# Three root operations of a language model layer made one, gathers straight from the ids, and the router norm's subtract and scale on GpSimd

## The diff under test

The two adjacent statistics tiles mv2 and mv3 become halves of one tile, and the three roots of norm 2, rms and norm 3 become one `pow` on six numbers a partition, run once a step in GpSimd's slot 0, whether or not all three groups are there. The subtract and scale of norm 3 move from VectorE's slot 2 to GpSimd's slot 1. The gathers take their addresses from the tile of all ids; the copy into idx goes. The router norm's task and rms's waits are adapted. The root of the first norm stays as it was.

```diff
-            "st3": (9, -3), "xn3": (2, -4), "g1": (10, -4), "g2": (0, -5), "g3": (1, -5), "r1": (5, -5),
+            "st3": (9, -3), "g1": (10, -4), "g2": (0, -5), "g3": (1, -5), "r1": (5, -5),
             "r2": (6, -5)}
-POOL_PLAN = {"SO": (1, -3), "VL": (0, 0), "rms": (1, -3), "scatter": (7, -5), "R2": (11, 3), "XL": (5, 2), "R1": (7, 3),
-             "gather": (2, 4), "R3": (10, -3), "H0": (8, 3), "PW": (10, 4), "X3L": (4, -4)}
...
+def upto(groups, per):
+
+    return per * max(0, min(groups, NG))
...
-        mhalf = sb("mhalf", [P, GB], F32)
+        mhalf = sb("mhalf", [P, 3, GB], F32)
...
-        idx = sb("idx", [P, 3, GB], I32)
...
-        mv2 = sb("mv2", [P, GB, 2], F32)
-        mv3 = sb("mv3", [P, GB, 2], F32)
+        mvs = sb("mvs", [P, 2, GB, 2], F32)
+        mv2, mv3 = mvs[:, 0], mvs[:, 1]
+        var = sb("var", [P, 3, GB], F32)
+        rs = sb("rs", [P, 3, GB], F32)
         bst2 = sb("bst2", [P, GB, 6], F32)
         bst3 = sb("bst3", [P, GB, 6], F32)
         rs1 = sb("rs1", [P, 2, GB], F32)
-        rs2 = sb("rs2", [P, 2, GB], F32)
-        rs3 = sb("rs3", [P, 2, GB], F32)
         nb2 = sb("nb2", [P, 2, GB], F32)
-        rms = sb("rms", [P, 2, GB], F32)
...
+            setup(pool.memset(mvs[:, :, :, :], 1.0))
+            setup(pool.memset(sumsq[:, :], 1.0))
+            setup(pool.memset(var[:, :, :], 1.0))
...
-            def norm_terms(rs, mv, bias, at, off, mv_set, v_set, rs_set, b_set):
-
-                apart(pool, mv_set, at.val(off, GB, GB))
-                pool.tensor_scalar(rs[:, 0, :], mv[:, :, 1], 1.0, 1e-5, ALU.mult, ALU.add).then_inc(v_set, 1)
-                pool.tensor_scalar(bias[:, 0, :], mv[:, :, 0], -1.0, 0.0, ALU.mult, ALU.add).then_inc(b_set, 1)
-                ge(pool, v_set, at.val(off, 1, 1))
-                pool.tensor_tensor(rs[:, 1, :], rs[:, 0, :], mhalf[:, :], ALU.pow).then_inc(rs_set, 1)
-                ge(pool, b_set, at.val(off, 2, 1))
-                ge(pool, rs_set, at.val(off, 1, 1))
-                pool.tensor_tensor(bias[:, 1, :], bias[:, 0, :], rs[:, 1, :], ALU.mult).then_inc(b_set, 1)
+                pool.tensor_tensor(dst[:, 1, :], dst[:, 0, :], mhalf[:, 0, :], ALU.pow).then_inc(done, 1)
+
+            def roots(at):
+
+                n = at.const - FIRST + 1
+                ge(pool, S["nb2_set"], 2 * (n - 1))
+                ge(pool, S["mv2_set"], upto(at.const + 3, GB))
+                ge(pool, S["mv3_set"], upto(at.const - 3, GB))
+                ge(pool, S["xn_set"], upto(at.const + 2, GB))
+                ge(pool, S["xh_set"], upto(at.const + 2, GB))
+                ge(pool, S["xn3_set"], upto(at.const - 4, GB))
+                ge(pool, S["h1_set"], upto(at.const - 3, GB))
+                pool.tensor_scalar(var[:, 0:2, :], mvs[:, :, :, 1], 1.0, 1e-5, ALU.mult, ALU.add).then_inc(S["var_set"], 1)
+                pool.tensor_scalar(nb2[:, 0, :], mvs[:, 0, :, 0], -1.0, 0.0, ALU.mult, ALU.add).then_inc(S["nb2_set"], 1)
+                ge(pool, S["sq_set"], upto(at.const - 2, GB))
+                pool.tensor_scalar(var[:, 2, :], sumsq[:, :], 1.0 / D, 1e-6, ALU.mult, ALU.add).then_inc(S["var_set"], 1)
+                pool.wait_ge(S["var_set"], 2 * n)
+                pool.tensor_tensor(rs[:, :, :], var[:, :, :], mhalf[:, :, :], ALU.pow).then_inc(S["rs_set"], 1)
+                pool.wait_ge(S["nb2_set"], 2 * n - 1)
+                pool.wait_ge(S["rs_set"], n)
+                pool.tensor_tensor(nb2[:, 1, :], nb2[:, 0, :], rs[:, 0, :], ALU.mult).then_inc(S["nb2_set"], 1)
...
+                if due("XN3"):
+
+                    off = POOL_PLAN["XN3"][1]
+                    ge(pool, S["x3_set"], at.val(off, 2, 0))
+                    pool.wait_ge(S["rs_set"], at.const - FIRST + 1)
+                    for b in range(GB):
+                        pool.tensor_scalar(xn3[:, b, :], row[at.par(off)][:, b, D:2 * D], mv3[:, b, 0:1], rs[:, 1, b:b + 1],
+                                           ALU.subtract, ALU.mult).then_inc(S["xn3_set"], 1)
...
-                if due("rms"):
-                    off = POOL_PLAN["rms"][1]
-                    rsqrt(rms, sumsq[:, :], S["sq_set"], at.val(off, GB, GB), (S["rq_set"], at.val(off, 1, 1)),
-                          S["rms_set"], 1e-6, 1.0 / D)
-                if due("R2"):
-
-                    off = POOL_PLAN["R2"][1]
-
-                    ge(pool, S["xh_set"], at.val(off, GB, 0))
-                    ge(pool, S["xn_set"], at.val(off, GB, 0))
-                    norm_terms(rs2, mv2, nb2, at, off, S["mv2_set"], S["v2_set"], S["rs2_set"], S["nb2_set"])
+                if slot == 0:
+                    roots(at)
...
-                    apart(pool, turns_in[c], at.turned(off - 3, 32) if at.active(off - 3) else 0)
-                    pool.tensor_copy(idx[:, c, :], ids[:, bass.ds(at.val(off, GB, 0), GB)]).then_inc(S["idx_set"], 1)
-
                     ge(pool, S["pw_ready"], at.val(off, 1, -2))
-                    apart(pool, S["idx_set"], at.val(off, 1, 1))
                     for b in range(GB):
                         pool.indirect_dma_start(
                             out=turn[:, c, b, :], out_offset=None, in_=turns,
-                            in_offset=bass.IndirectOffsetOnAxis(ap=idx[:, c, b:b + 1], axis=0))\
+                            in_offset=bass.IndirectOffsetOnAxis(ap=ids[:, at.val(off, GB, b):at.val(off, GB, b) + 1], axis=0))\
...
-                if due("R3"):
-
-                    off = POOL_PLAN["R3"][1]
-                    rsqrt(rs3, mv3[:, :, 1], S["mv3_set"], at.val(off, GB, GB), (S["v3_set"], at.val(off, 1, 1)),
-                          S["rs3_set"], 1e-5)
...
-                            ge(act, S["nb2_set"], at.val(off, 2, 2))
+                            ge(act, S["nb2_set"], 2 * (at.const - FIRST + 1))
                             ge(act, S["xs_set"], at.val(off, 2, 0))
                             ge(act, S["f3_ready"], at.val(off, 1, 0))
                             for to, done in ((xn[:, b, :], "xn_set"), (xs[:, b, 0:D], "xh_set")):
-                                nc.scalar.activation(to, h0[:, b, :], ACT.Identity, scale=rs2[:, 1, b:b + 1],
+                                nc.scalar.activation(to, h0[:, b, :], ACT.Identity, scale=rs[:, 0, b:b + 1],
...
-                            ge(act, S["rq_set"], at.val(off, 1, 0))
+                            ge(act, S["var_set"], 2 * (at.const - FIRST + 1))
...
-            def apply(dst, src, mv, rs, done):
-                for b in range(GB):
-                    V.tensor_scalar(dst[:, b, :], src[:, b, :], mv[:, b, 0:1], rs[:, 1, b:b + 1],
-                                    ALU.subtract, ALU.mult).then_inc(done, 1)
...
-                for name, st, mv, used, n in (("1", bst, mv1, "e1_set", GB), ("2", bst2, mv2, "nb2_set", 2),
-                                              ("3", bst3, mv3, "xn3_set", GB)):
+                for name, st, mv in (("1", bst, mv1), ("2", bst2, mv2), ("3", bst3, mv3)):
                     if due("ag" + name):
 
                         off = DVE_PLAN["ag" + name][1]
-                        ge(dve, S[f"v{name}_set"], at.val(off, 1, 0))
-                        ge(dve, S[used], at.val(off, n, 0))
+                        if name == "1":
+                            ge(dve, S["v1_set"], at.val(off, 1, 0))
+                            ge(dve, S["e1_set"], at.val(off, GB, 0))
+                        else:
+                            ge(dve, S["var_set"], 2 * (at.const - FIRST + 1))
+                            ge(dve, S["nb2_set"], 2 * (at.const - FIRST) + 1)
+                            ge(dve, S["xn3_set"], upto(at.const - 3, GB))
...
-                    ge(dve, S["rms_set"], at.val(off, 1, 1))
+                    ge(dve, S["rs_set"], at.const - FIRST + 1)
...
-                            scalar=rms[:, 1, b:b + 1],
+                            scalar=rs[:, 2, b:b + 1],
...
-                if due("xn3"):
-                    off = DVE_PLAN["xn3"][1]
-                    ge(dve, S["rs3_set"], at.val(off, 1, 1))
-                    ge(dve, S["x3_set"], at.val(off, 2, 0))
-                    apply(xn3, row[at.par(off)][:, :, D:2 * D], mv3, rs3, S["xn3_set"])
```

More of the change, by code:

```diff
@@ L61 @@
             "c1": (3, -2), "c2": (7, -2), "c3": (8, -2), "E1": (5, 3), "E2": (7, 3), "st2": (10, 3), "h1": (9, -3),
[1 row of a table removed]
[1 row of a table added]
             "r2": (6, -5)}
-POOL_PLAN = {"SO": (1, -3), "VL": (0, 0), "rms": (1, -3), "scatter": (7, -5), "R2": (11, 3), "XL": (5, 2), "R1": (7, 3),
-             "gather": (2, 4), "R3": (10, -3), "H0": (8, 3), "PW": (10, 4), "X3L": (4, -4)}
+POOL_PLAN = {"SO": (1, -3), "XN3": (1, -4), "VL": (0, 0), "scatter": (7, -5), "XL": (5, 2), "R1": (7, 3),
+             "gather": (2, 4), "H0": (8, 3), "PW": (10, 4), "X3L": (4, -4)}
 PE_TASKS = sorted(PE_PLAN, key=lambda name: PE_PLAN[name][0])
@@ L309, in build @@
         names = ("x_in_done emb_in consts_in w_in wqkv_set ones_set pads_set setup_pool ids_t ids_x ids_done "
```

(39 more changed lines are left out.)

## The program it belongs to

```python
t = turns[ids]                                    # gather, 8 numbers a token
emb = einsum(t ** [0..4], poly) + pos             # 192 wide
h0 = norm(emb, 1e-12) * gamma + beta
x = layernorm(h0, 1e-5)                           # norm 2
q1, k1, v = split(x @ W1); q2, k2, _ = split(x @ W2)      # 12 heads of 16
o = (softmax(q1 @ k1.T / 4) - lam * softmax(q2 @ k2.T / 4)) @ v
o = o * rsqrt(mean(o * o) + 1e-6) * norm_w        # rms
h1 = h0 + o @ W_proj + b_proj
x3 = layernorm(h1, 1e-5)                          # norm 3, the router's
top = argmax(x3 @ Wg + bg)                        # one of 4 experts
out = h1 + gelu(x3 @ W1[top] + b1[top]) @ W2[top] + b2[top]
```

## The kernel as it stood

| | |
|---|---|
| time, median of 3 runs | 970.38 us (967.92 to 971.03) |
| the profiled execution's own time | 968.5 us |
| its span | 966.4 us |
| busy: PE, DVE, ACT, POOL | 813.4, 750.3, 635.3, 588.2 us |

### One profiled run, no edit

The page is one execution under the profiler, slowest core; times in us unless marked ns, Lnnn a source line. Parts: engine busy times, 40 slices in busy tenths (PEclk is TensorE's granted clock), DMA queues, the critical chain, the costliest instruction groups (busy, mean ns, idle before and its releaser), DMA issues.

```text
span 966.4 us, 35167 instructions
## 1 busy us (share of the span) xinstructions
PE 813.4 (84%) x11931; PEld 635.9 (66%) x11932; DVE 750.3 (78%) x2085; ACT 635.3 (66%) x1409; POOL 588.2 (61%) x1055
## 2 busy tenths in 40 slices
PE   1677999999998989899899998865179999999994
PEld 0445677676776767677677776553168787788884
DVE  2667899999999999999999998754556666666663
ACT  0336788888888888878888888656344444445451
POOL 6855778888888888888888875334502232323232
PEclk9969999999999999999999999777579999999998
DMA  3477557666665766765776666454232222323220
GB/s 86 77 112 119 110 107 145 132 127 133 139 113 144 134 127 128 130 141 123 133 139 119 139 145 121 102 172 127 95 111 86 84 93 75 100 75 96 79 80 6
DMA packets 157315, 108.82 MB, mean 113 GB/s; under 512 B 17652, under 2 KB 146790, under 8 KB 157174
## 3 DMA queue, kind: packets, MB, share of 16 engines
q1 hardware_dynamic: 141554, 79.94, 40.1%
q0 software_dynamic: 9504, 19.68, 7.5%
q10 hardware_dynamic: 6116, 7.36, 2.6%
HBM read 59.91 MB, written 47.20 MB: 111 GB/s over the span
## 4 chain that ended last, share of the span: by engine, by line
PE 36%; POOL 34%; issue 11%; DMA 6%; DVE 5%; ACT 3%; SPq 2%; ACTq 1%; POOLq 1%; DVEq 0%
PE s_bank L868 6%; PE t_bank L868 6%; PE o_bank L880 6%; PE misc L880 5%; POOL routed L563 4%; DMA Qs_all<-nmT 4%; POOL turn L587 4%; POOL rs L501 3%; PE misc L683 2%; POOL h L607 2%; PE misc L727 2%; POOL hb L609 2%; POOL Vl L543 2%; POOL e L601 2%; PE o_bank L830 2%
## 5 line engine op out<-in xcount | busy, mean ns | idle before, releaser
L950 ACT ACTIVATE probs<-t_bank 128x512 f32<-128x512 f32 x384 | 226.9, 594 | 107.0 <-PE t_bank L803 98.0
L1196 DVE TENSOR_REDUCE nm<-s_bank 128x4 f16<-128x512 f32 x384 | 254.3, 679 | 31.7 <-PE s_bank L790 28.5
L637 POOL DMA_INDIRECT out_dram<-xn,tokens x70 | 72.8, 1040 | 187.4 <-DVE xn L1440 176.0
L727 PE MATMUL misc<-xT,wqkv 128*128 128x256 f16 x960 | 128.4, 284 | 11.8 <-DVE o L1294 4.7
L727 PEld LDWEIGHTS misc<-xT,wqkv 128*128 128x128 f16 x960 | 92.0, 101 | 35.0 <-issue 10.5
L803 PE MATMUL t_bank<-Qs_all,Ks_all 49*128 49x128 f16 x1536 | 77.4, 221 | 15.7 <-DMA Qs_all<-nmT 9.8
L790 PE MATMUL s_bank<-Ks_all,Qs_all 48*128 48x128 f16 x1536 | 79.1, 223 | 13.3 <-DVE nm L1196 13.3
L587 POOL DMA_INDIRECT turn<-in_L_tok_turns_dram,idx x64 | 65.5, 1023 | 34.6 <-POOL idx L582 24.8
L563 POOL DMA_INDIRECT routed<-row,slot_i x64 | 64.0, 999 | 36.3 <-DVE slot_i L1312 20.0
L1422 DVE CAST Qs_all<-probs 128x512 f16<-128x512 f32 x105 | 47.2, 449 | 48.4 <-ACT probs L1064 48.4
L891 ACT ACTIVATE xT<-misc 128x768 f16<-128x768 f16 x50 | 40.6, 812 | 67.1 <-PE misc L683 67.1
(11 more groups left out here) (187 smaller groups left out, 2003.9 us busy)
## 6 DMA issues: line engine op xcount, KB each, us to landing
Qs_all<-qk_dram SPq DMA_DIRECT2D x192, 96.0 KB
Ks_all<-qk_dram SPq DMA_DIRECT2D x192, 96.0 KB
row<-routed SPq DMA_DIRECT2D x35, 400.0 KB, 3.1
qk_dram<-qkh SPq DMA_DIRECT2D x32, 256.0 KB
qk_dram<-qkl SPq DMA_DIRECT2D x32, 256.0 KB
qk_dram<-qkh SPq DMA_DIRECT2D x32, 128.0 KB, 2.0
qk_dram<-qkl SPq DMA_DIRECT2D x32, 128.0 KB, 2.2
hb<-in_L_ffn_W_dram ACTq DMA_DIRECT2D x1, 2304.0 KB, 19.8
```

The costliest lines, as they stand in the source:

```text
L727: mm = pe.matmul(m[:, half * GT:half * GT + GT], wqkv[:, r, part, t * P:t * P + P], xT[:, k, :], start=i == 0, stop=i == len(TERMS) - 1)
L950: nc.scalar.activation(probs[k % PROBS][:, :], t_bank[k % 2][:, :], ACT.Exp, scale=SCALE)\
L1196: V.tensor_reduce(nm[at.par(off)][:, b, k % 2, 4 * (cc // 2):4 * (cc // 2) + 4], s_bank[k % 2][:, :].rearrange("n (i m) -> n i m", i=4), A ...
```

## Timing with the edit

Change in run time: +0.87%.

The changed kernel takes 977.05 us (973.95 to 980.8, 5 runs) against 969.21 us for the kernel before, measured beside it: a ratio of 1.0087, with a 95% interval of 1.0064 to 1.011. It is slower by 0.9%, where 946 us was forecast. Its profiled execution has a span of 975.3 us, 8.9 us more than before.

A forecast was written before the change was run, and what follows sets the result against it. GpSimd was taken to pace the steady steps of about 18.5 us, VectorE close behind. A step of 17.6 us, 0.9 us less over some 27 steps, saves 24 us: 970.4 - 24 gives 946 us, range 932 to 964.

The forecast's parts named there:

- GpSimd's sum: GpSimd, each steady step: 2.4 us lost, 1.0 us gained, net 1.4 us less, so it needs about 17.1 us.
- The subtract and scale: Two 128x192 operations added to GpSimd each step: 1.0 us together, from a same-size product Vl taking 0.51 us.
- Two roots fewer: GpSimd, each step: of four roots of about 0.7 us two go, 1.4 us, with one small operation of 0.2 us.
- the wait before the first gather: GpSimd, each step: about 0.5 us of the 0.8 us wait goes, the address no longer hanging on a fresh result.
- the copy of the ids: GpSimd, each step: the idx copy goes, saving 0.15 us.
- The new step of 17.6 us: Steady steps: GpSimd about 17.1 us, TensorE and VectorE 16.7 to 16.8 with small waits; 0.9 us less over some 27 steps.
- VectorE's busy time: VectorE, each step: two operations of 0.41 us go, about 0.75 us as they overlap, down to 16.7 us.
- The first steps: 0 to 3 us allowed for the joint root's lateness and for the root run in the first and last steps.
- The way to the other side that was named: Joint root stalls 1.5 us, GpSimd operation 0.9 instead of 0.5 us: steps grow 0.3 us, kernel 978 us; slower 0.07.

## Looking back

### Why the prediction was wrong

The forecast was that GpSimd would shed 1.4 us a step and the kernel 24 us; it became 0.9% slower, a ratio of 1.0087 (1.0064 to 1.011).

**The main cause is the subtract and scale moved to GpSimd.** With those two operations alone put back on VectorE, all else changed, the kernel took 966.2 us beside 970.6 us for the kernel before, a ratio of 0.9954 (0.9925 to 0.9984), instead of 977.05 us. Between the profiled executions of these two, 12.7 us apart, 8.8 us lie in the steady steps and 3.8 us in the last steps before the expert stage. Moved alone, the two operations made the kernel take 1028.1 us, a ratio of 1.0612. They take 1.007 us each on GpSimd and about 0.41 us on VectorE, and GpSimd's sequence has no idle time to hold 2.0 us more: in the changed kernel its step is 18.66 us, and with the scaling left out (0.76 us an instruction) the step was 18.14 us, shorter by 0.52 us where the two instructions were shorter by 0.49 us.

**GpSimd's sum, two terms mis-sized.**
- The subtract and scale were put at 0.5 us each, from a product of two tensors of the same size that takes 0.51 us. They take 1.0 us: 1.0 us a step too little in the sum. The row was of another form; one with a single operation and one scalar per partition takes 0.76 us here.
- Two roots fewer were counted as 1.4 us, with a joint root as long as a single one. The root of two numbers a partition takes 0.70 us and of six 1.34 us. Three of 0.70 us became one of 1.34 us, which saves 0.76 us instead of 1.4 us.
- These two errors are 1.6 us a step, the whole distance between the forecast -1.4 us and the measured +0.18 us. The other terms held about: the wait before the first gather fell by 0.66 us, from 0.83 to 0.17 us, where 0.5 us was counted, and the copy of the ids is gone.
- The Trainium skill, GPSIMD Engine Reference, section Engine selection, calls elementwise work with one input on GpSimd roughly line rate and with two inputs about twice as slow as on VectorE. This trace disagrees for the form with scalars per partition: one input, 192 columns, 1.007 us on GpSimd against 0.41 us on VectorE.

**The new step of 17.6 us, and what stands behind GpSimd.** The prediction had TensorE and VectorE busy 16.7 to 16.8 us and small waits. With the work back on VectorE and GpSimd waiting 1.5 us a step, most steps still took 18.10 us; in the step looked at, 14 us of them are VectorE's instructions and their gaps one after another, and the rest is mostly TensorE's. With the direct gathers alone GpSimd's sequence was 0.84 us shorter, and the steps took 18.48 us at the least and 18.82 us in the mean, the kernel a ratio of 1.0002. So close behind GpSimd's sequence of 18.48 us stands the loop of VectorE and TensorE, at 18.1 to 18.5 us in these two kernels. Both keep the subtract and scale on VectorE, where the pair is 0.76 us of those 14 us; with it on GpSimd, GpSimd set the step each time, so whether 17.6 us could then be reached stays open. How long the loop is in the kernel before is not shown either, since two kinds of VectorE's own instructions took 0.5 us a step more with the direct gathers. That the profile before had GpSimd without idle time was true and not enough.

**VectorE's busy time is not a fixed sum.** With the joint root alone in place, a VectorE copy of two integers a partition took 1.195 us in the median, where it took 0.40 us before and 0.16 us beside an idle GpSimd, and its subtraction of two SBUF tensors of 192 columns 0.52 us instead of 0.41 us. All its copies of half a microsecond or more end 0.02 to 0.04 us after a GpSimd instruction ends, and some of them last over the ends of earlier ones. GpSimd had 1.5 us a step to spare in that kernel, and it took a ratio of 1.0077 all the same. The Trainium skill, Advanced Engine Details and Errata, section Mode Summary, says that VectorE's second SBUF port is shared with GpSimd, so that instructions in a two-port mode block each other with GpSimd's; the copy's durations agree, though no run changed the copy's form or place to prove the port. With the direct gathers added to that kernel the copy's median fell to 0.42 us and most steps from 18.77 to 18.10 us. The order of GpSimd's tasks thus sets time on VectorE, which the sum did not have. In the changed kernel, where the copy has a median of 0.67 us, VectorE's busy time fell by 18 us instead of 24 us.

**The first steps, 5.0 us.** The prediction set 0 to 3 us aside for the joint root's lateness and for the first and last steps together. The tenth group's hb (h0 with the projection's bias, which GpSimd writes once for each group) comes 5.0 us later. With the joint root behind the first two steps' gathers 2.8 us of them went away, and the time stayed at 976.95 us: the last group's scatter came only 0.2 us earlier.

**The last steps before the expert stage, 6.9 us.** From the 29th group's second scatter to the last group's it took 29.4 us before, 36.4 us after, 32.5 us with the joint root alone, and 33.6 us with the subtract and scale alone on GpSimd: 3.1 and 4.1 us more, together 7.2 us beside the 6.9 us measured for both. Few groups are left there, and GpSimd stands idle 6.43 us until VectorE has the statistics of norm 3 (mvs). The joint block follows them within 0.3 us and the subtract and scale stand behind it, so what counts is their length:

```profile
689.73 0.25 DVE L1169 BATCH_NORM_AGGREGATE mvs<-bst 128x2 f32<-128x6 f32 x2
```

```profile
690.22 0.20 POOL L517 TENSOR_SCALAR var<-mvs 128x4 f32<-128x4 f32 x1 [6.43 <-issue]
...
691.05 1.36 POOL L522 TENSOR_TENSOR rs<-var,mhalf 128x6 f32<-128x6 f32 x1
...
693.28 3.10 POOL L549 TENSOR_SCALAR xn<-row,mvs,rs 128x192 f32<-128x192 f32 x2
...
698.25 1.12 POOL L575 DMA_INDIRECT routed<-row,slot_i  x1 [0.17 <-issue]
```

For the last group, from the end of the statistics to the end of the subtract and scale it takes 1.8 us before, 3.1 us with the joint root alone, 5.4 us with the subtract and scale alone on GpSimd and 6.4 us with both. The pair of operations takes 3.1 us here, 2.0 us in the steady steps, while VectorE subtracts two SBUF tensors of 1152 columns beside it. ScalarE copies these rows next: it waits 5.5 and 8.0 us for those of the last two groups, 0.75 and 3.4 us before the change.

ScalarE's copies of the expert weights, which hb's tile holds by then, stand in its program among these: the first before the copy of one group's rows, the second behind it. Before and after the change:

```profile
668.77 1.48 ACT L891 ACTIVATE w1f<-hb 128x1536 f16<-128x1536 f32 x1
674.43 1.47 ACT L891 ACTIVATE w1f<-hb 128x1536 f16<-128x1536 f32 x1
```

```profile
669.23 1.48 ACT L894 ACTIVATE w1f<-hb 128x1536 f16<-128x1536 f32 x1
679.66 1.47 ACT L894 ACTIVATE w1f<-hb 128x1536 f16<-128x1536 f32 x1
```

5.7 us lay between their starts before, 10.4 us after: the late subtract and scale hold up the weights as well.

**The way to the other side that was named** put 978 us, and that the measured 977 us lies so close is luck. It had the operation at 0.9 us (measured 1.0 us), which was right. It also had a stall of 1.5 us a step for the joint root's lateness, and ScalarE waits 0.4 us for it. And its terms do not give its number: -1.4 us, 0.8 us for the two operations and 1.5 us make 0.9 us more a step, not 0.3 us, and over 27 steps 995 us. The forecast gave all this 7 chances in 100.

**What stays open.** From the 31st group's hb to the 29th group's second scatter, the stretch with the load of the expert weights, it took 105.7 us before, 99.6 us after and 98.5 to 102.6 us in the other kernels but one, which took 98.9 us with by far the latest start. Why the kernel before is the slowest there, which hides 6.1 us of the loss, was not tried; so the 0.9% are the sum of a larger loss and this gain. Nor was it tried whether the copy of the token numbers in another slot would make the joint root pay.

### What to carry to other kernels

Cost a moved instruction from a row of its own form: operand kinds, number of operations and number of elements, since on GpSimd a fused operation of two with scalars per partition cost twice a product of tensors, and a power went up with its elements. Where one engine shows no idle time, ask how far behind the next limit stands before counting the whole saving, and read the last steps of a pipeline apart, where a joined or later operation is paid in full. An engine's busy time can change when its neighbour's order changes: compare the mean of the unchanged instructions too.

### What the runs showed of the hardware that was not expected

- GpSimd's power with -0.5 takes 0.70 us on 128x2 and 1.34 us on 128x6, 0.16 us for each further number a partition, where its multiply and add take 0.19 us on 128x2 and on 128x4.
- GpSimd's subtract and scale with scalars per partition takes 1.007 us on 128x192, the subtraction alone 0.76 us, the product of two tensors 0.51 us.
- An indirect gather whose address was written just before waits 0.8 us, and 0.17 us with an address that had long been there.
- VectorE's copy of 128x2 integers took from 0.15 to 1.215 us, and with the joint root alone all 21 copies of 0.5 us or more ended 0.02 to 0.04 us after a GpSimd instruction did.
